# One-hots and queries in 16 bits, and a reordered sum of values, in a graph-attention kernel

**Trace summary.** How to read it: one execution, slowest core, us unless ns; L and a number is a source line. 1 busy time by engine, 2 the same in 40 slices (tenths; PEclk the granted TensorE clock), 3 DMA queues, 4 the chain that set the end, 5 groups by cost and what they waited for, 6 DMA issues and landing times. The chain is left out here.

```text
span 6673.9 us, 101303 instructions
## 1 busy us (share of the span) xinstructions
PE 4750.4 (71%) x23608; PEld 3981.0 (60%) x23609; DVE 3974.1 (60%) x9155; ACT 2030.1 (30%) x3608; POOL 2606.0 (39%) x2520
## 2 busy tenths in 40 slices
PE   4466666665546666656543666449999999999997
PEld 2255555553224444444312555349999999999987
DVE  5377777775446666666666777754444465444443
ACT  0122222221123433333441000124444443334332
POOL 0366666661046666656200000014444444334432
PEclk7788888887866666666556666569999999999999
DMA  0333333331145555555310333233334444323332
GB/s 19 98 101 101 101 100 102 101 102 51 47 116 151 154 154 153 150 151 152 101 60 17 98 95 94 72 121 142 146 138 150 149 161 145 114 107 145 128 133 79
DMA packets 539822, 751.09 MB, mean 113 GB/s; under 512 B 57984, under 2 KB 437279, under 8 KB 539615
## 3 DMA queue, kind: packets, MB, share of 16 engines
q1 hardware_dynamic: 456382, 517.43, 23.2%
q0 software_dynamic: 83232, 231.06, 12.7%
HBM read 586.87 MB, written 161.41 MB: 112 GB/s over the span
## 5 line engine op out<-in xcount | busy, mean ns | idle before, releaser
L2029 PE MATMUL ps<-moving,parts 128*128 128x384 f32 (+1 forms) x11662 | 2023.5, 332 | 79.0 <-POOL moving L1967 42.0
L528 POOL DMA_INDIRECT arena<-table_kv,arena x1664 | 1639.5, 985 | 998.6 <-issue 410.7
L2029 PEld LDWEIGHTS ps<-moving,parts 128*128 128x128 f32 x11662 | 1959.8, 189 | 111.8 <-issue 42.2
L1967 POOL CAST moving<-counts 128x1152 fp32r<-128x1152 uint8 (+1 forms) x833 | 944.3, 1134 | 2452.0 <-PE ps L2029 1247.4
L2092 ACT ACTIVATE moving<-counts 128x1152 fp32r<-128x1152 uint8 (+1 forms) x714 | 727.3, 1023 | 907.0 <-PE ps L2029 897.5
L2235 DVE CAST moving<-counts 128x1152 fp32r<-128x1152 uint8 (+1 forms) x476 | 620.1, 1303 | 628.2 <-PE ps L2029 628.2
L291 ACT ACTIVATE counted<-ps 128x392 uint8<-128x392 f32 x1568 | 727.7, 499 | 449.7 <-PE ps L282 271.3
L282 PE MATMUL ps<-by_place,by_lo 128*128 128x392 bf16 x1568 | 632.7, 526 | 156.4 <-DVE by_place L252 137.4
L272 DVE TENSOR_TENSOR slots<-slots,counted 128x196 uint16 x1568 | 409.1, 261 | 504.5 <-issue 332.2
L642 PE MATMUL ps<-arena 128*128 x1680 | 304.1, 337 | 368.2 <-issue 201.1
L814 PE MATMUL ps<-ident,arena 128*128 128x128 f32 x832 | 196.6, 380 | 518.8 <-DVE arena L540 264.0
(11 more groups left out here) (291 smaller groups left out, 4610.4 us busy)
## 6 DMA issues: line engine op xcount, KB each, us to landing
counts<-adjacency SPq DMA_DIRECT2D x105, 2352.0 KB, 8.5
adjacency<-slots SPq DMA_DIRECT2D x784, 98.0 KB
edge_values<-arena SPq DMA_DIRECT2D x208, 256.0 KB
arena<-edge_values SPq DMA_DIRECT2D x208, 256.0 KB, 3.1
arena<-table_kv,arena POOLq DMA_INDIRECT x1664
counts<-adjacency SPq DMA_DIRECT2D x14, 1568.0 KB, 6.5
table_kv<-arena POOLq DMA_DIRECT2D x14, 896.0 KB, 4.8
rest<-table_norm SPq DMA_DIRECT2D x60, 192.0 KB, 5.8
```

The costliest lines, as they stand in the source:

```text
L528: pool.indirect_dma_start(m.ring4[r][:, k * 2 * D:(k + 1) * 2 * D], None, table, bass.IndirectOffsetOnAxis(m.src[:, j * HALF + k:j * HALF ...
L1967: pool.tensor_copy(to, of).then_inc(by_pool, 1)
L2029: mm = pe.matmul(m.bank(g % 2, n * P), d.parts[SOURCE[u]][:, s + q, t_, :], moving[:, q * n * P:(q + 1) * n * P], start=(s + q == 0 and t_ ...
```

**Starting point.**

| what | before |
|---|---|
| median of three runs | 6674.35 us |
| profiled execution / span | 6675.66 / 6673.9 us |
| mean granted TensorE clock | 0.788 |
| busy PE / PEld / DVE / ACT / POOL | 71% / 60% / 60% / 30% / 39% |
| `project0`, from its first product to the first gather | 183 to 264 us |
| a table load of ScalarE in it, once per group | 7 of 1283 ns |
| `attend` | 264 to 1581 us |
| `project1` | about 1750 to 1890 us |
| `score` | 1890 to 3270 us |
| `sum_values` | 3676 to 4252 us |
| a bf16 weight load, a 392-column bf16 product (L282) | 129 ns, 526 ns |
| the dense part that follows, to the end | 29% of the chain in L2029 |

**Computes.**

```python
# layer 0: 8 heads of 16
Q, K, V = h @ Wq.T, h @ Wk.T, h @ Wv.T
score = einsum('ehd,ehd->eh', K[src], Q[dst]) / sqrt(16)
s = exp(clip(score, -5.0, 5.0))
wV = segment_sum(V[src] * s, dst);  z = segment_sum(s, dst)
h_attn = wV / (z + 1e-06)
# layer 1: 4 heads of 32
score = einsum('ehc,ehc->eh', q[dst], k[src]) / sqrt(32)
p = exp(score - segment_max(score, dst)[dst])
alpha = p / maximum(segment_sum(p, dst)[dst], 1e-16)
out = segment_sum(v[src] * alpha, dst)
# ...
```

**Patch.** The one-hots of both sweeps and of the sum of values are made in bf16 from 16-bit operands, four steps interleaved, in a ring of four. They are turned by a bf16 product with a bf16 identity. The queries are kept as three bf16 parts whose sum is the float32 value, and each query product becomes three bf16 products that accumulate. Where the one-hot multiplies float32 values, ScalarE first converts it to float32. In `score` TensorE turns two halves ahead instead of one after the other. In `sum_values` products no longer wait for the additions of the half before but may run up to three halves ahead, the block numbers are loaded once per half instead of once per four, and one-hots are made by one instruction instead of two. `project0` and `project1` are unrolled over their seven groups and split the queries into the three parts, on ScalarE and VectorE; the table of `project0` is stored by SyncE from two buffers in turn instead of by GpSimd from one.

```diff
...
+        kept = [self.q[:, k * PART:(k + 1) * PART] for k in range(2)]
+        self.parts0 = [p.bitcast(BF16) for p in kept + [self.feat[:, 0:PART]]]
+        self.parts1 = [p.bitcast(BF16) for p in kept + [big[:, SC:SC + PART]]]
...
+        self.hitT16 = split(turned[:, 0:UNROLL * P // 2].bitcast(BF16), 2, HALF, P)
...
+            self.local16 = take(COLS, F16)
+            self.hit16 = split(take(4 * HALF * P, BF16), 4, P, HALF)
+            self.ident16 = take(P, BF16)
...
+def hits16(dve, m, ct, r, first):
+    return dve.tensor_tensor(m.hit16[:, r], ct.fours[:, 0:P, :], copies(m.local16[:, ds(first, HALF)], 1, P), ALU.is_equal)
+def turn16(pe, m, bank, r):
+    for k in range(HALF):
+        mm = pe.matmul(bank[:, k * P:(k + 1) * P], m.hit16[:, r, :, k], m.ident16, start=True, stop=True)
+    return mm
...
+def queries16(pe, m, parts, bank, h, at):
+    for k in range(HALF):
+        for n, part in enumerate(parts):
+            mm = pe.matmul(bank[:, k * P:(k + 1) * P], m.hitT16[:, h, k, :], part[:, ds(at[k] * D, D)],
+                           start=(n == 0), stop=(n == len(parts) - 1))
+    return mm
...
             def products(j, r):
+                pe.wait_ge(converted, j + 1)
                 pe.wait_ge(weighted, j + 1)
                 pe.wait_ge(added, (j + 1) * HALF)
                 for k in range(HALF):
-                    mm = pe.matmul(summed(k), m.hit4[:, r, k, :], m.msg[:, r % 2, k, :], start=True, stop=True)
+                    mm = pe.matmul(summed(k), m.hit[:, r % 2, k, :], m.msg[:, r % 2, k, :], start=True, stop=True)
...
             def turn(j, r):
                 pe.wait_ge(hit_ready, j + 1)
                 wait(pe, copied, j - 1)
-                for k in range(HALF):
-                    mm = pe.transpose(m.bank(4 + r % 2)[:, k * P:(k + 1) * P], m.hit4[:, r, k, :], m.ident[:, :])
-                mm.then_inc(turned, 1)
+                turn16(pe, m, m.bank(4 + r % 2), r).then_inc(turned, 1)
             def queries(j, h):
                 at = load_blocks(pe, regs, m, j * HALF)
                 pe.wait_ge(copied, j + 1)
                 wait(pe, multiplied, j - 1)
-                for k in range(HALF):
-                    mm = pe.matmul(m.bank(6 + h)[:, k * P:(k + 1) * P], m.hitT[:, h, k, :],
-                                   m.q[:, ds(at[k] * D, D)], start=True, stop=True)
-                mm.then_inc(q_ready, 1)
+                queries16(pe, m, m.parts0, m.bank(6 + h), h, at).then_inc(q_ready, 1)
...
+                act.activation(m.hitT16[:, h], m.bank(4 + h).rearrange("p (k n) -> p k n", k=HALF), ACT.Copy).then_inc(copied, 1)
+            def convert(j, r):
+                act.wait_ge(hit_ready, j + 1)
+                wait(act, used, j * HALF)
+                act.activation(m.hit[:, r % 2], m.hit16[:, r].rearrange("p n k -> p k n"), ACT.Copy).then_inc(converted, 1)
...
-                wait(dve, used, j * HALF)
-                hits4(dve, m, (r + 2) % 4, (j + 2) * HALF).then_inc(hit_ready, 1)
+                wait(dve, converted, j - 1)
+                hits16(dve, m, ct, (r + 2) % 4, (j + 2) * HALF).then_inc(hit_ready, 1)
...
+            def half(j, r):
+                turn(j + 2, (r + 2) % 4)
                 for k in range(HALF):
-                    mm = pe.matmul(m.bank(6 + h)[:, k * P:(k + 1) * P], m.hitT[:, h, k, :],
-                                   m.q[:, ds(at[k] * D, D)], start=True, stop=True)
-                mm.then_inc(q_ready, 1)
+                    count_product(pe, m, ct, j + AT_GROUPS, r, k, k, HALF)
+                queries(j + 1, (r + 1) % 2)
...
-                wait(dve, turned, j)
-                hits(dve, m, (r + 1) % 2, (j + 1) * HALF).then_inc(hit_ready, 1)
+                wait(dve, turned, j - 1)
+                hits16(dve, m, ct, (r + 2) % 4, (j + 2) * HALF).then_inc(hit_ready, 1)
...
-            with pe.Fori(0, TURNS) as i:
-                for h in range(2):
-                    j = 2 * i + h
-                    pe.wait_ge(hit_ready, j + 1)
-                    pe.wait_ge(weighted, j + 1)
-                    pe.wait_ge(weights_ready, j + 1)
-                    pe.wait_ge(added, j * HALF + HALF)
-                    for k in range(HALF):
-                        pe.matmul(m.bank(h * HALF + k, A1), m.hit[:, h, k, :], m.msg[:, h, k, 0:A1],
-                                  start=True, stop=True).then_inc(used, 1)
+            def half(j, r):
+                pe.wait_ge(hit_ready, j + 1)
+                pe.wait_ge(weights_ready, j + 1)
+                pe.wait_ge(weighted, j + 1)
+                wait(pe, added, (j - 3) * HALF)
+                for k in range(HALF):
+                    mm = pe.matmul(summed(r, k), m.hit[:, r % 2, k, :], m.msg[:, r % 2, k, 0:A1], start=True, stop=True)
+                mm.then_inc(used, 1)
...
+            def half(j, r):
+                wait(act, used, j - 1)
+                act.activation(m.msg[:, r % 2, :, D:A1],
+                               m.weight[:, ds(j * (HALF * H1), HALF * H1)].rearrange("p (k n) -> p k n", n=H1),
+                               ACT.Copy).then_inc(weights_ready, 1)
+                act.wait_ge(hot, j + 1)
+                act.activation(m.hit[:, r % 2], m.hit16[:, r].rearrange("p n k -> p k n"), ACT.Copy).then_inc(hit_ready, 1)
...
+            def add(j, r, k, at):
+                to = m.sums[:, ds(at[k] * A1, A1)]
+                wait(dve, added, j * HALF + k)
+                dve.tensor_tensor(to, to, summed(r, k), ALU.add).then_inc(added, 1)
+            def weigh(j, r, part):
+                first = j * HALF + part.start
+                return dve.tensor_tensor(
+                    m.msg[:, r % 2, part, 0:D].rearrange("p k (n c) -> p k n c", c=C1),
+                    m.ring4[r].rearrange("p (k n) -> p k n", k=HALF)[:, part, 0:D].rearrange("p k (n c) -> p k n c", c=C1),
+                    copies(m.weight[:, ds(first * H1, 2 * H1)].rearrange("p (k n) -> p k n", n=H1), 3, C1), ALU.mult)
+            def one_hots(j, r):
+                wait(dve, hit_ready, j - 3)
+                hits16(dve, m, ct, r, j * HALF).then_inc(hot, 1)
+            def half(i, j, r, first=False):
+                wait(dve, used, j - 1)
+                dve.wait_ge(read[r], 16 * i + 16)
+                weigh(j, r, slice(0, 2))
+                if first:
+                    weigh(j, r, slice(2, 4)).then_inc(weighted, 1)
+                    one_hots(j + 1, (r + 1) % 4)
+                    return
+                at = load_blocks(dve, regs, m, (j - 2) * HALF)
+                back = (r + 2) % 4
+                add(j - 2, back, 0, at)
+                weigh(j, r, slice(2, 4)).then_inc(weighted, 1)
+                add(j - 2, back, 1, at)
+                one_hots(j + 1, (r + 1) % 4)
+                add(j - 2, back, 2, at)
+                add(j - 2, back, 3, at)
...
-                        op = dve.tensor_tensor(m.hit[:, h, part], copies(m.number[:, :], 1, 2),
-                                               copies(m.local[:, ds(first_step, 2)], 2, P), ALU.is_equal)
...
+def first_part(act, parts, g, q, signal):
+    c = slice(g * GN, (g + 1) * GN)
+    act.activation(parts[0][:, c], q, ACT.Copy).then_inc(signal, 1)
...
+def first_rest(dve, parts, g, q, signal):
+    c = slice(g * GN, (g + 1) * GN)
+    dve.tensor_tensor(q, q, parts[0][:, c], ALU.subtract).then_inc(signal, 1)
...
-            with dve.Fori(0, GROUPS) as g:
-                dve.wait_ge(stage_free, g + 1)
-                for b in range(0, GB, 2):
-                    dve.wait_ge(projected, g * GB + GB + b + 1)
-                    dve.tensor_copy(m.q[:, ds((g * GB + b) * D, D)], m.bank(b)[:, 0:D])
-                    dve.tensor_copy(m.stage_c[:, b * 2 * D:(b + 1) * 2 * D], m.bank(b)[:, D:3 * D]).then_inc(dve_out, 1)
+            for g in range(GROUPS + 2):
+                if g < GROUPS:
+                    wait(dve, stored[g % 2], 16 * (g // 2))
+                    wait(dve, low, g - 2)
+                    for b in range(0, GB, 2):
+                        dve.wait_ge(projected, g * GB + b + 1)
+                        dve.tensor_copy(q(g)[:, b * P:(b + 1) * P], m.bank(b)[:, 0:D])
+                        op = dve.tensor_copy(kv[g % 2][:, b * 2 * D:(b + 1) * 2 * D], m.bank(b)[:, D:3 * D])
+                    op.then_inc(dve_out, 1)
+                if 0 <= g - 1 < GROUPS:
+                    dve.wait_ge(high, g)
+                    first_rest(dve, m.parts0, g - 1, q(g - 1), rest)
+                if g >= 2:
+                    dve.wait_ge(middle, g - 1)
+                    third_part(dve, m.parts0, g - 2, q(g - 2), low)
...
+                    first_part(act, m.parts0, g, q(g), high)
+                if g >= 1:
+                    act.wait_ge(rest, g)
+                    second_part(act, m.parts0, g - 1, q(g - 1), middle)
...
+            for g in range(GROUPS):
                 act.wait_ge(done, g + 1)
-                act.activation(m.stage_d[:, 0:GN], m.feat[:, ds(g * GN, GN)], ACT.Identity,
```

(147 more changed lines are left out.)

94 lines of the change are left out of this document (49 added, 45 removed).

**Estimate beforehand.** VectorE's instructions and the register loads between them were taken to pace both sweeps, with the sum of values also waiting for products. 52 + 48 + 77 + 25 = 202 us less gave 6472 us, range 6390 to 6560.

**Effect.** The kernel now needs 1.8% more time.

The kernel after takes 6793.69 us, the median of eight runs (6788.39 to 6798.22); the kernel before took 6674.81 us beside it. The ratio is 1.0179, with a 95% interval of 1.0168 to 1.019: 119 us slower, where 202 us faster was forecast.

A forecast was written before the change was run, and what follows sets the result against it.

The forecast's parts named there:

- The 52 us of `attend`: In attend, the cheaper one-hot on VectorE's path saves 0.285 us per half, 59 us, taken as 52.
- The way to a slower end: TensorE in attend: loads not hidden behind short products at low clock, +120 us, kernel about 6700 us; slower 0.04.
- The 48 us of `score`: In score, the cheaper one-hot on VectorE's path saves 0.285 us per half, 59 us, taken as 48.
- The 77 us of the sum of values: Sum of values: one one-hot instruction fewer, less waiting, an added register load; a half falls from 2.77 to about 2.4 us.
- The wait for products: In the sum of values, 82.7 us in 400 or 0.57 us per half should mostly go, as products run ahead.
- the register load: In the sum of values, one register load per half counts against the saving, at 0.42 us each.
- The projections: Unrolling project0 removes seven table loads and overlaps stores, perhaps 25 of its 81 us; project1 gains little.

**Why the prediction was wrong.**

The main cause: in `attend` TensorE's round sets the pace, and the change lengthened it. TensorE takes the queries of a half (four steps of 128 edges) by twelve bf16 products, each with its own weight load, instead of four float32 ones. The twelve took 1.67 us at the high clock, where most of the float32 blocks of the kernel before ran and took 1.15 us. And the granted clock fell from 0.83 to 0.57, which slowed the float32 products for the sum. From the start of the queries to the next turning a half took 2.16 us instead of 1.61, and from the start of the sum's products to the next queries 3.36 instead of 3.07; the shorter turning gave back 0.30. So a half rose from 6.20 to 6.82 us. With eight of the twelve products left out and nothing else changed, `attend` fell from 1452 to 1299 us. That is more than the 130 us that the stage had gained, but it leaves TensorE less query work than the kernel before had; no run put the four float32 products back, so how the 130 us divide between the stream and the clock is not shown.

- **The 52 us of `attend`: the step that failed.** The prediction took VectorE's instructions as the pace of the stage, so that less work there would be less time, and put TensorE's longer query stream at nothing in its sum. The saving itself was real: the one-hot went from 707 to 425 ns and VectorE's work in the stage from 965 to 913 us. But TensorE had little room. In the kernel before it stood idle only 0.16 us per half between the end of the queries and the next turning. The rest of its idle time lay ahead of the queries, where it waits for the signal of the sum's products, loads registers and, for 124 us in 1200, waited for VectorE's multiplication. In the kernel after that last wait was down to 1.4 us: TensorE no longer waited for VectorE there. These are its idle times ahead of the queries from 300 to 1500 us, before and after:

```profile
L642 PE MATMUL ps<-arena 128*128 x1536 | 278.4, 337 | 346.7 <-issue 192.5 <-DVE arena L726 123.8 <-remote 30.4
```

```profile
L563 PE MATMUL ps<-arena 128*128 x2110 | 303.3, 275 | 236.9 <-issue 232.7 <-ACT arena L695 2.9 <-DVE arena L760 1.4
```

  A mean busy share of 67% did not show this. The two engines hand work back and forth: VectorE waits for the count products, and TensorE's next turning waits for VectorE's one-hot. VectorE's idle time in front of the counts' one-hots rose from 71 to 219 us in 1200 us.
- **The way to a slower end came, but not by the condition it was given.** The prediction said that if loads don't hide behind short products at the low clock, `attend` would rise to 6.9 us per half, or by 120 us, and the kernel would take about 6700 us. `attend` took 1452 / 208 = 6.98 us per half, by 130 more; the kernel took 94 us more than that forecast, with `score` 29 us longer instead of unchanged. A slower kernel was given 4 in 100, and one of the same time, within 2%, 2 in 100. At the low clock the twelve products were the shorter form, 1.72 us against 2.07 for the four float32 ones; they cost at the high clock, 1.67 against 1.15. The Trainium skill, "TensorE: Matmul & The Clock Gate", section "Back-to-back issue gap", says that in a stream of load and product pairs the spacing is set by both operations; the trace agrees in that the twelve pairs hardly answer to the clock, 0.14 us each at either level.
- **The clock, a second part.** Its granted share fell from 0.83 to 0.57, between levels of 1.2 and 2.4 GHz, and a record of the sum's float32 products went from 328 to 427 ns. The prediction held the clock fixed, though it named a low clock in its way to a slower end. Filler products of 512 columns brought it to 0.88 and `attend` from 1452 to 1396 us; the same fillers with 4 columns left it at 0.60 and `attend` at 1464. That is 56 to 68 us that come with the clock while the stream is long, after the fillers' own time on TensorE is paid; even so the stage stayed 74 us above before. With four query products instead of twelve and a clock of 0.55 it was 23 us below before, and with the fillers added to that, at 0.82, 14 us longer again.
- **Order makes part of the cost.** The count products stood behind the turning, in the kernel before as in the one after. Put ahead of it, they let the kernel run in 6678 us, no different from before (ratio 0.9994 to 1.0023), with VectorE's wait for them at 108 us in 1200 instead of 219 and `attend` at 1341 us.
- **The 48 us of `score` failed as well.** VectorE's work fell by 51 us and the stage grew by 29. VectorE's work per half was 4.2 of 6.6 us, and less of it only meant more idle time: its wait for the query products grew from 16 to 94 us in 1200. But those products did not pace the stage either. With four of them instead of twelve in `score` that wait went from 94 to 3 us, VectorE stood idle in front of the counts' additions instead, 420 us where it had been 338, and the stage took 1406 us instead of 1410. In runs that left `score` alone it took 1408 to 1433 us, a spread nearly as large as the 29 us; what paces it, and what made it longer, stays open. The data rate was the same in both kernels, 148 and 146 GB/s over the stage, but no run took transfers away.
- **The 77 us of the sum of values were 27.** The wait for products, 83 us in 400, did go to 4, as forecast, and the register load showed: VectorE idles 54.4 us in 400, 0.36 us in each half, with nothing but that ahead of the first addition. Two sizes were wrong. The instruction behind a one-hot starts 0.34 us after it, so dropping one saved 0.34, not 0.41 us; and two additions now stand side by side, of which the second starts 0.43 instead of 0.20 us after the first, since each waits for the one before. A half took 553 / 208 = 2.66 us, not 2.4. The 0.42 us that the prediction took for a register load came near the 0.36 by luck: it was a mean over both sweeps of idle time that lay unevenly, 11.5 us at the 384 additions of a stretch of `attend` and 272.8 us at the 737 of an equal one of `score`. The two additions side by side:

```profile
4001.13 0.28 DVE L990 TENSOR_TENSOR arena<-arena,ps 128x132 f32 x1
...
4001.56 0.29 DVE L990 TENSOR_TENSOR arena<-arena,ps 128x132 f32 x1 [0.15 <-DVE arena L990]
4001.80 0.43 DVE L994 TENSOR_TENSOR arena<-arena 128x256 f32<-128x256 f32 x1
4002.57 0.29 DVE L990 TENSOR_TENSOR arena<-arena,ps 128x132 f32 x1 [0.34 <-issue]
```

  This is VectorE's timeline in the sum of values of the kernel after: L990 are additions, L994 the weighting.
- **The projections came near the forecast**: 28 us less in `project0` (25 forecast), where ScalarE's table loads of 1.28 us fell from seven to one, and 5 more in `project1`, where little gain was forecast. How much of the 28 us came from the overlapped stores was not tried apart.

**What to carry to other kernels.**

Before pricing a saving on the busiest engine, look at where in the half the engine that hands it work stands idle: TensorE was busy 67% of the time here and had 0.16 us per half of room in front of the block that VectorE waits for. Price a new form of a product by its own block on TensorE, at each of the two clock levels: twelve bf16 products for four float32 ones lost 0.52 us at the high level and won 0.35 us at the low one. Put products that others wait for ahead of those that must wait themselves. A change that alters TensorE's stream can alter its clock, as here from 0.83 to 0.57, and so the time of products that it doesn't touch.

**What the hardware showed that was not expected.**

A product's signal can come long after its drawn end. In the kernel after, count products in `attend` signalled about 1.15 us late in the mean, and up to 2.3 us in the half from 1001.87 us; with four query products instead of twelve the mean was under 0.1 us, and in the kernel before 0.24 us. With the 512-column fillers and a clock of 0.88 it was still about 0.9 us, so the low clock alone does not make the delay. The trace has 59 to 81% of these signals, so the means are rough. The Trainium skill, "Perfetto Trace Analysis", section "Tensor Engine Instruction (MATMUL, LD_WEIGHTS)", says that the end of a product in a profile is estimated, while its semaphore is raised once PSUM has acknowledged the bytes; the trace agrees that the two can lie apart. Held signals came in bursts 34 to 43 ns apart, six of them within 0.21 us, although the four float32 products among them are drawn 0.45 us apart. The Trainium skill, "TensorE: Matmul & The Clock Gate", section "The cost: per-tile semaphore tail", says that increments raised by products are serialized, at about 26 ns each; here the step is 34 to 43 ns. Serializing can account for a spacing, not for the 2 us before it; what held the signals back stays open. In the sum of values of the kernel after, which has float32 products of nearly the same shape and no gathers, signals came 0.01 us after the drawn end.
